# A four-layer graph network: ten dense blocks moved between layers, and the joint pass reordered

**Profile.** One profiled execution on the slowest core, in us unless ns is written; L12 is line 12 of the kernel. 1 busy time (PEld: TensorE's weight loads), 2 busy tenths in 40 slices (PEclk: granted clock), 3 DMA queues, 4 the chain that ended last, 5 costly groups with the idle time before them and its releaser, 6 DMA issues.

```text
span 2553.2 us, 36090 instructions
## 1 busy us (share of the span) xinstructions
PE 1934.2 (76%) x10529; PEld 1483.8 (58%) x10529; DVE 1535.7 (60%) x2999; ACT 1027.5 (40%) x2103; POOL 1621.2 (63%) x1639
## 2 busy tenths in 40 slices
PE   2888887887887777766556788875787777887885
PEld 1556555655655566655545666664565566666664
DVE  4345454554554699987767888874655555434433
ACT  0444444444444455643333565652333333222221
POOL 5777777777777566667777477745777200776323
PEclk9999999999999899988888999997777666555555
DMA  4343333333333244444444333321111111121110
GB/s 106 62 65 69 69 69 69 69 69 69 69 69 69 71 114 128 116 111 110 109 108 113 83 77 76 78 64 32 37 40 25 36 29 37 37 57 42 35 44 20
DMA packets 240473, 175.57 MB, mean 69 GB/s; under 512 B 104547, under 2 KB 201430, under 8 KB 240342
## 3 DMA queue, kind: packets, MB, share of 16 engines
q1 hardware_dynamic: 189226, 143.14, 22.2%
q0 software_dynamic: 51200, 31.92, 7.6%
HBM read 117.40 MB, written 62.26 MB: 70 GB/s over the span
## 4 chain that ended last, share of the span: by engine, by line
POOL 32%; PE 24%; DVE 20%; issue 18%; ACT 3%; DMA 2%; DVEq 1%; SPq 0%; POOLq 0%; ACTq 0%
PE bank L791 15%; POOL e_rows L680 15%; POOL slot_table L684 8%; POOL src_spread L680 8%; DVE d_x L1100 6%; PE bank L782 5%; DVE d_var L1094 4%; PE bank L884 2%; DVE d_u L1109 2%; ACT d_sq L926 2%; DVE d_inv L1097 1%; DVE e_hidS L1094 1%; DVE e_new L1100 1%; DVE e_var L1094 1%; PE bank L860 1%
## 5 line engine op out<-in xcount | busy, mean ns | idle before, releaser
L680 POOL DMA_INDIRECT e_rows<-in_x_dram,index_all x400 | 395.8, 990 | 145.0 <-issue 121.3
L684 POOL DMA_INDIRECT out_dram<-node_all,index_all x200 | 199.9, 999 | 345.4 <-DMA out_dram<-d_x 170.6
L926 ACT ACTIVATE d_sq<-d_u 125x512 f32<-125x512 f32 x400 | 245.2, 630 | 267.6 <-DVE d_u L1124 134.8
L1094 DVE TENSOR_REDUCE d_var<-d_sq 125x8 f32<-125x512 f32 x400 | 262.7, 677 | 37.9 <-ACT d_sq L926 36.5
L1100 DVE TENSOR_TENSOR d_x<-d_u,d_inv 125x512 f32<-125x512 f32 x400 | 277.1, 693 | 13.7
L1109 DVE TENSOR_TENSOR d_u<-bank,bias 125x512 f32<-125x512 f32 x300 | 201.2, 686 | 117.6 <-PE bank L791 113.4
L938 ACT ACTIVATE d_rowsT<-bank 128x500 f32<-128x500 f32 x300 | 164.9, 583 | 256.6 <-PE bank L782 256.6
L680 POOL DMA_INDIRECT node_all<-edge_rows,source_all x200 | 202.9, 1015 | 96.6 <-issue 63.7
L680 POOL DMA_INDIRECT slot_wide<-slot_table,index_all x200 | 193.8, 969 | 109.9 <-issue 57.3
L680 POOL DMA_INDIRECT src_spread<-spread_table,source_all x200 | 196.4, 982 | 105.0 <-issue 61.9
L684 POOL DMA_INDIRECT slot_table<-edge_all,index_all x200 | 216.1, 1081 | 60.9 <-issue 60.9
(11 more groups left out here) (212 smaller groups left out, 4511.2 us busy)
## 6 DMA issues: line engine op xcount, KB each, us to landing
e_mask<-same_row SPq DMA_DIRECT2D x100, 250.0 KB, 4.4
d_rows<-in_x_dram SPq DMA_DIRECT2D x100, 224.0 KB
out_dram<-d_x SPq DMA_DIRECT2D x100, 224.0 KB
e_mask<-forget_row SPq DMA_DIRECT2D x50, 250.0 KB, 3.4
edge_rows<-e_hidS SPq DMA_DIRECT2D x50, 227.5 KB
edge_rows<-e_new SPq DMA_DIRECT2D x50, 224.0 KB
e_rows<-edge_rows SPq DMA_DIRECT2D x50, 224.0 KB
e_rows<-in_x_dram,index_all POOLq DMA_INDIRECT x400
```

The costliest lines, as they stand in the source:

```text
L680: pool.indirect_dma_start(out=o, out_offset=None, in_=table, in_offset=bass.IndirectOffsetOnAxis(ap=idx_col, axis=0)).then_inc(s, 16)
L684: pool.indirect_dma_start(out=table, out_offset=bass.IndirectOffsetOnAxis(ap=idx_col, axis=0), in_=i, in_offset=None, bounds_check=N - 1, ...
L926: act.activation(o_sq, u, ACT.Square).then_inc(squared, 1)
L1094: dve.tensor_reduce(o_var, i_sq, AX.X, ALU.add).then_inc(summed, 1)
```

**Starting point.**

| what | value |
|---|---|
| median of 3 runs | 2538.86 us (2534.81 to 2548.05) |
| the profiled execution | 2554.87 us, its span 2553.2 us |
| busy share of the span: TensorE, VectorE, ScalarE, GpSimd | 76%, 60%, 40%, 63% |
| layer 0, 25 steps | about 25 to 830 us, 31.9 us a step |
| layer 1, ten steps with two blocks | 23.8 us a step (chain: 1008.41 to 1055.98 us is two), VectorE 97% busy |
| layer 1, steps with one block | 21.1 us a step (chain: 1196.37 to 1301.74 us is five), GpSimd 77% busy |
| lone blocks | about 1426 to 1740 us, 9.9 us a block |
| joint pass, steps 0 to 11, with blocks or draining | about 1757 to 2169 us |
| joint pass, from step 12 | 2169 to 2540 us, 27.3 us a step |

**Task.**

```python
x = _layernorm(x + _L0_gnn_ref(x, src, dst, edge_attr_32, ...))  # message MLP, segment_sum by dst, update MLP
x = _layernorm(x + _L1_gnn_ref(x, src, dst, W1, b1))             # segment_sum(x[src], dst) @ W1.T + b1
x = _layernorm(x + _L2_gnn_ref(x, src, dst, gamma, beta))        # mean and std over a node and its messages
x = _layernorm(x + _L3_gnn_ref(x, src, dst, W_edge, b_edge, W_res, b_res))
# L3: msg = relu([x_i, x_j - x_i] @ W_edge + b_edge); agg = segment_max(msg, dst); agg + x @ W_res + b_res
```

**Patch.** The ten extra blocks stand beside the last ten steps of layer 0 instead of the first ten of layer 1, one beside each half; the number of blocks is the same at the start of the lone blocks. The spread runs in lone block 27 of 0 to 29, with two lone blocks behind it. In the joint pass VectorE scales the rows of step t + 1 at the end of layer 2 of step t, runs layer 3's scan in the first round in place of the second, and its bias one round later. ScalarE writes layer 3's relu into the lower half of the transposed rows, so that one product with a stacked weight (`w_last`) takes the place of two.

```diff
-    TWICE = 10
+    SINGLE = 15
     ALONE = 30
+    SPREAD_AT = 27
...
-        base = {0: 1, 1: STEPS + 2, 2: 2 * STEPS + TWICE + 2, 3: 2 * STEPS + TWICE + ALONE + 2}
+        base = {0: 1, 1: 2 * STEPS - SINGLE + 2, 2: 3 * STEPS - SINGLE + 2, 3: 3 * STEPS - SINGLE + ALONE + 2}
...
+            def step0(t, blocks):
+                if blocks == 2:
+                    for c in range(2):
+                        dense_step(0, base[0] + 2 * t - SINGLE + c, [layers[0](t, c)])
+                else:
+                    dense_step(0, base[0] + t, [layers[0](t, c) for c in range(2)])
...
-                if blocks == 2:
-                    for c in range(2):
-                        dense_step(1, base[1] + 2 * t + c, [layers[1](t, c)])
-                else:
-                    dense_step(1, base[1] + TWICE + t, [layers[1](t, c) for c in range(2)])
+                dense_step(1, base[1] + t, [layers[1](t, c) for c in range(2)])
...
-            with eng.Fori(3, STEPS) as t:
-                step0(t)
+            with eng.Fori(3, SINGLE) as t:
+                step0(t, 1)
+            with eng.Fori(SINGLE, STEPS) as t:
+                step0(t, 2)
...
-            with eng.Fori(0, ALONE - 1) as t:
+            with eng.Fori(0, SPREAD_AT) as t:
                 dense_step("alone", base[2] + t)
-            dense_step("alone", base[2] + ALONE - 1, [spread()])
+            dense_step("alone", base[2] + SPREAD_AT, [spread()])
+            with eng.Fori(SPREAD_AT + 1, ALONE) as t:
+                dense_step("alone", base[2] + t)
...
# TensorE, layer3
-                products(b1, D, ((e_rowsT[c], w_l3[:, 0:D]), (e_hid[c], center2[:, 0:D])), prod[c])
+                products(b1, D, ((e_rowsT[c], w_last[:, :]),), prod[c])
...
# ScalarE, layer3
-                act.activation(e_hid[c][0:D, :], e_msg[c][:, :], ACT.Relu, bias=col_be[:, :]).then_inc(z_relu[c], 1)
+                act.activation(e_rowsT[c][D:D2, :], e_msg[c][:, :], ACT.Relu, bias=col_be[:, :]).then_inc(z_relu[c], 1)
+                yield
                 yield
                 yield from tail(3, t, c)
...
# VectorE
+                link(dve.tensor_copy(w_last[a:b, :], (w_l3, center2)[h][a:b, a:b]))
...
-            def layer2(t, c):
+            def scale(t, c):
                 dve.wait_ge(got_spread[c], 16 * CT * t + 16 * CT)
                 dve.wait_ge(spread_dve, DVE_STAGE["spread_kept"])
                 dve.wait_ge(own_rows[c], 32 * (STEPS + t) + 32)
                 wide = lambda a: tile_cols(a, t, c).unsqueeze(2).to_broadcast([P, CT, D])
                 dve.tensor_tensor(e_src[c][:, :, 0:D], e_rows[c][:, :, 0:D], wide(own_spread), ALU.mult)
                 dve.tensor_tensor(e_src[c][:, :, D:D2], node_tiles(t, c), wide(src_spread), ALU.mult).then_inc(scaled[c], 1)
-                yield
+
+            def layer2(t, c):
+                if isinstance(t, int) and t == 0:
+                    scale(0, c)
+                    yield
                 dve.wait_ge(mix_out[c], t + 1)
...
                 yield from norm(e_var[c][:, :], e_sq[c][:, :, :], e_inv[c][:, :], e_std[c][:, :], e_new[c][:, :, :],
                                 e_u[c][:, :, :], mix_sq[c], mix_sum[c], mix_std[c], mix_inv[c], mix_new[c], t + 1)
+                if not (isinstance(t, int) and t == STEPS - 1):
+                    scale(t + 1, c)
 
             def layer3(t, c):
                 b1 = e_bank[c][1]
-                yield
                 dve.wait_ge(vz[c], t + 1)
                 scan(3, t, c, e_agg[c], b1[0:D, 0:CE], e_agg[1 - c], D, ALU.add, ALU.max)
                 dve.wait_ge(scanned[c], L[3].n0 + t + 1)
                 dve.tensor_tensor(e_msg[c][:, :], b1[D:D2, 0:CE], e_agg[c][0:D, :], ALU.add).then_inc(z_in[c], 1)
+                yield
+                yield
                 yield
                 bias_rows(3, t, c)
```

More of the change, by code:

```diff
@@ L89, in build_gnn @@
         w_pair = sb("w_pair", [128, 128])
+        w_last = sb("w_last", [128, D])
         w_xj = sb("w_xj", [128, D])
@@ L348, in dense_step, with step1 @@
                 in_turn(*chains)
-            def step0(t):
-                dense_step(0, base[0] + t, [layers[0](t, c) for c in range(2)])
-            def step1(t, blocks):
+            def step0(t, blocks):
[4 more added lines that the diff above has]
+                    dense_step(0, base[0] + t, [layers[0](t, c) for c in range(2)])
+            def step1(t):
                 if resolve is not None and not (isinstance(t, int) and t == STEPS - 1):
                     resolve(t + 1)
-                if blocks == 2:
-                    for c in range(2):
-                        dense_step(1, base[1] + 2 * t + c, [layers[1](t, c)])
-                else:
-                    dense_step(1, base[1] + TWICE + t, [layers[1](t, c) for c in range(2)])
+                dense_step(1, base[1] + t, [layers[1](t, c) for c in range(2)])
             def step3(t, mix=True, last=True, blocks=1):
@@ L377, in phases @@
             dense_step("alone", base[1] - 1)
[L378 to L383, removed]
-            with eng.Fori(0, ALONE - 1) as t:
+            step1(0)
+            with eng.Fori(1, STEPS - 1) as t:
+                step1(t)
+            step1(STEPS - 1)
+            with eng.Fori(0, SPREAD_AT) as t:
                 dense_step("alone", base[2] + t)
-            dense_step("alone", base[2] + ALONE - 1, [spread()])
+            dense_step("alone", base[2] + SPREAD_AT, [spread()])
+            with eng.Fori(SPREAD_AT + 1, ALONE) as t:
+                dense_step("alone", base[2] + t)
             step3(0, last=False)
@@ L391, in phases @@
                 step3(t)
-            with eng.Fori(DRAINED, STEPS) as t:
+            with eng.Fori(DRAINED, STEPS - 1) as t:
                 step3(t, blocks=0)
+            step3(STEPS - 1, blocks=0)
             step3(STEPS, mix=False, blocks=0)
@@ L512, in store, with step0 @@
                 rows_dma(sp, edge_rows(tables[l], t, c), rows, stored[c])
-            def step0(t):
+            def step0(t, blocks):
+                if blocks == 2:
+                    n = base[0] + 2 * t - SINGLE
+                    for c in range(2):
+                        load(0, t, c)
+                        load_dense(n + c)
+                        store(0, t - 1, c)
+                        store_dense(n + c - 5)
+                    return
                 n = base[0] + t
@@ L523, in step0, with step1 @@
                     store_dense(n - 5)
-            def step1(t, blocks):
-                first = base[1] + (2 * t if blocks == 2 else TWICE + t)
+            def step1(t):
                 for c in range(2):
                     load(1, t, c)
-                    if c < blocks:
-                        load_dense(first + c)
-                    if not isinstance(t, int) or t > 0:
+                load_dense(base[1] + t)
+                store_dense(base[1] + t - 5)
+                if not isinstance(t, int) or t > 0:
+                    for c in range(2):
                         store(1, t - 1, c)
-                    if c < blocks:
-                        store_dense(first + c - 5)
             def step3(t, mix=True, last=True, block=True, block_out=True):
@@ L554, in _ @@
             for t in range(4):
-                step0(t)
-            with sp.Fori(4, STEPS) as t:
-                step0(t)
+                step0(t, 1)
+            with sp.Fori(4, SINGLE) as t:
+                step0(t, 1)
+            with sp.Fori(SINGLE, STEPS) as t:
+                step0(t, 2)
             load_dense(base[1] - 1)
@@ L560, in _ @@
             all_stored(0)
[L561 to L565, removed]
+            step1(0)
+            with sp.Fori(1, STEPS) as t:
+                step1(t)
             load_dense(base[2])
@@ L568, in _ @@
             all_stored(1)
-            with sp.Fori(1, ALONE) as t:
+            with sp.Fori(1, SPREAD_AT + 1) as t:
+                load_dense(base[2] + t)
+                store_dense(base[2] + t - 5)
+            load_dense(base[2] + SPREAD_AT + 1)
+            sp.wait_ge(spread_dve, DVE_STAGE["spread_ready"])
+            sp.dma_start(spread_table[:, 0].rearrange("(g t m) -> t g m", g=2, t=HALF),
+                         spread_both[:, :, :, :].rearrange("t g p k -> t g (p k)")).then_inc(spread_out, 16)
+            store_dense(base[2] + SPREAD_AT - 4)
+            with sp.Fori(SPREAD_AT + 2, ALONE) as t:
                 load_dense(base[2] + t)
@@ L572, in _ @@
             step3(0, last=False)
-            sp.wait_ge(spread_dve, DVE_STAGE["spread_ready"])
-            sp.dma_start(spread_table[:, 0].rearrange("(g t m) -> t g m", g=2, t=HALF),
-                         spread_both[:, :, :, :].rearrange("t g p k -> t g (p k)")).then_inc(spread_out, 16)
             with sp.Fori(1, FULL) as t:
```

**Outcome.** Run time went down by 3.3%.

The kernel after takes 2456.13 us, median of 4 runs (2452.64 to 2458.70), against 2537.21 us for the kernel before in the same comparison: a ratio of 0.9671, 95% interval 0.9641 to 0.9702, so 81 us faster. The profiled execution of before took 2554.87 us, some 17 us over its median, so differences read between the two traces add up to 99 us and not to 81. So the 17 us seem to lie behind that, in the joint pass, and the gains that the two traces show there may together be that much too large; no second trace of before was taken.

The account below looks back on a forecast made before the run. Three engines bound the kernel in turn: GpSimd issues without a break in layer 0, TensorE's own chain sets the joint step. 80 - 27 - 100 - 85 - 5 = -137 us gave 2402 us, range 2330 to 2480.

Parts of the forecast that it names:

- Blocks in layer 0: Layer 0: ten steps of 31.9 us take one more block each, estimated at 40 us a step, +80 us.
- Layer 1: Layer 1: ten steps fall from 23.8 to the 21.1 us of the one-block steps, -27 us.
- Joint steps without blocks: Joint pass: thirteen steps without blocks fall from 27.3 to about 19.5 us, -100 us.
- The wall behind them: End of the kernel: the final 200 scatters at 1.29 us, 258 us, allow little more gain.
- Joint steps with blocks: Joint pass: twelve steps with blocks gain about 7 us each, -85 us.
- worst case: VectorE's scan, now first, blocks its dense work: joint pass gains only 60 us, doubled layer 0 steps reach 47 us; 2602 us.
- The spread among lone blocks: Lone blocks: the spread moved among them hides part of one wait, -5 us.

**Why the prediction was right, and where its sum was off.**

**The main cause.** Forecast were 2402 us, with a range of 2330 to 2480; measured were 2456.13 us. The joint pass got shorter by far more than the block move cost. With the ten blocks put back in layer 1 and the rest of the change kept, the kernel takes 2388.63 us: so the joint pass and the spread gain 149 us on the 2537.21 us of before, and the block move gives 67.5 us back. What is left is the measured 81 us. The forecast of 137 us had this shape, but both parts were off in the same direction: it had 53 us of cost for the blocks (measured 67.5) and 190 us of gains elsewhere (measured 149).

**Blocks in layer 0: right, a little low.** The step was that a second block fills TensorE beyond GpSimd's 31.9 us, for 80 us. The doubled step takes 41 us, and layer 0 ends 91 us later. GpSimd drops out as the limit (31.3 to 33.5 us busy of 50 in place of 38.4), and TensorE waits 2.7 us for the scan and 1.3 us for the relu in each half. The forecast had expected such waits because a half holds only one edge chain; the trace shows the waits, and no run tried that reason. Layer 1 gave back 29 us where 27 were forecast.

**Joint steps without blocks: right in the sum, not in its two parts.** A step falls from 27.3 to about 18.5 us, 102 us over the twelve steps from 12 to 24, where 100 were forecast over 13. The forecast had 3.9 us a step for the merged product and some 4 for VectorE's new order (scaling and scan earlier), as two terms of a sum. What each is worth turned out to depend on which comes first. With VectorE's order put back and the merged product kept, a step takes 23.9 us: the product gives 3.4 us and the order then 5.4. With the new order and the product in two terms, a step takes 19.3 us: the order gives 8.0 and the product then 0.7. So the order does most of it, and the two don't add up in the kernel's time either. In the old order the norm's sum stood behind the bias add, which waits for the product, so the product was on the chain, and alone it made the kernel before some 80 us faster (2468.62 us). In the new order the norm goes first and TensorE's product runs under it: with two terms again the kernel takes 2458.96 us, 3 us more and no more than the spread of the runs.

**The wall behind them: right.** The 200 scatters at 1.29 us were said to allow little more. After the change GpSimd issues them without a break, with 0.9 us of waits for results in place of 115.1. They start when the last dense block is stored. With 0.9 us of waits left, a faster step without blocks could buy almost nothing more (no run tried one); an earlier end of the dense blocks buys time one for one. Two runs that shortened the steps with blocks show it: with VectorE's first dense adds put ahead of the scan the scatters started 33.5 us earlier and the kernel gained 35.5 us, and with the bias add back in the third round they started 30.5 us earlier and it gained 29.7 us.

**Joint steps with blocks: the term that was mis-sized.** Some 7 us were forecast for each of 12 steps, 85 us; the traces show 48 (perhaps too many, since the profiled run of before was 17 us slower than its median), and 34.1 us a step with a block against 36.8. The 33 us that the forecast read for such a step was a mean over one step with a block and the four that drain the pipeline. The new order gave the steps with a block nothing: with the old order and the merged product they take 34.1 us as well. There TensorE waits 6.1 us a step for the norm's rows and 3.0 us for the scaled rows; in the new order it waits 9.6 us for the bias add instead. The forecast named the risk, VectorE's dense work behind the scan, only as its worst case. It happens in every step with a block, and the trace after shows two waits, one behind the scan and one behind the later bias:

```profile
1984.72 0.41 DVE L1243 TENSOR_TENSOR e_u<-bank,node_all 125x256 f32<-125x256 f32 x1
...
1989.80 1.23 ACT L942 ACTIVATE d_sq<-d_u 125x512 f32<-125x512 f32 x2 [10.21 <-DVE d_u L1127]
...
1992.86 1.15 ACT L942 ACTIVATE e_sq<-e_u 125x512 f32<-125x512 f32 x2
...
2004.94 0.75 DVE L1165 TENSOR_TENSOR f_u<-bank,bias 125x256 f32<-125x256 f32 x2
...
2005.42 1.93 PE L798 MATMUL bank<-ident,e_new 125*128 125x125 f32 x8 [9.55 <-DVE f_u L1165]
```

First, the edge rows are ready at 1985.1 us, but ScalarE squares them at 1992.9: in its list the dense blocks' squares stand ahead, and it sat idle 10.2 us for their input, which VectorE now makes behind the scan. The Trainium skill, "TensorE: Matmul & The Clock Gate", section "Architectural detail: the array is 16× 32×32, not 1× 128×128", says that ScalarE and VectorE take their queues strictly in order; the trace agrees, with 7.7 us between a ready input and its use. With the two dense adds that make this input put ahead of the scan, the step takes 30.7 us and the kernel 2420.61 us. Second, TensorE waits 9.6 us at the step's head for the bias add, which frees the PSUM bank that the transposes write into; the add was moved one round later and stands behind the dense chains. With the bias add back in the third round the step takes 30.2 us and the kernel 2426.45 us. Each of the two puts back a part of the old order. In both, most steps without a block still take 18.2 to 18.6 us, as in after, so the later bias add gained nothing there that shows. The two were not tried together.

**The spread among lone blocks: small, as forecast.** The traces show 2 us where 5 were forecast; no run here tried it by itself.

**What to carry to other kernels.**

In lists that several engines work through in order, an operation moved forward on one engine moves everything behind it back, and a second engine that waits for one of those holds up work of its own that was ready long before; look at such a move separately in each stage that shares the list. Two savings on one chain don't add up once the first hides the second, so measure each one alone and on top of the other. And once an end phase runs without a break, what counts is when it may start.

**What the runs showed of the hardware.**

TensorE's granted clock stayed low in a stretch in which the trace shows no idle time of it: in the joint steps without blocks, with the product in two terms, it was busy 50.00 of 50 us at a granted clock of 0.64 to 0.70 of full speed, a mean between the two levels of 1.2 and 2.4 GHz. In the kernel after, the fall comes in the middle of a run of products without a gap, half of which multiply a single row (the bias); the time from the start of one line to the next goes from 0.41 to 0.71 us:

```profile
2227.24 0.48 PE L807 MATMUL bank<-bias,ones_row 1*125 1x128 f32 x2
2227.65 0.48 PE L807 MATMUL bank<-w_gamma,e_srcT 128*125 128x128 f32 x2
2228.06 0.57 PE L807 MATMUL bank<-bias,ones_row 1*125 1x128 f32 x2
2228.57 0.79 PE L807 MATMUL bank<-w_gamma,e_srcT 128*125 128x128 f32 x2
2229.28 0.78 PE L807 MATMUL bank<-bias,ones_row 1*125 1x128 f32 x2
```

Whether those one-row products bring it on was not tried.
